# A two-layer relational graph kernel: the sum over duplicate targets as one 512-column product, its halves added on VectorE

### What does this kernel compute?

```python
h = relu(layernorm(x))
def layer(h, basis, comp, loop_w, bias):
    msg = sum(comp[etypes][:, b:b+1] * (h[src] @ basis[b]) for b in range(10)) * enorm
    return segment_sum(msg, dst, num_segments=N) + bias + h @ loop_w
h1 = relu(layer(h, basis1, comp1, loop_w1, bias1))
h2 = relu(layer(h1, basis2, comp2, loop_w2, bias2))
out = x + layernorm(h2 + h) * ln_g + ln_b
```

### Which lines change?

The low part of the messages is put beside the high part, in the second half of `hiB` (columns 256 to 511), where `loB` held it before. The duplicate product is then one product of 512 columns with one load of `same`: its left half is the sum of the high parts, its right half that of the low parts. ScalarE copies the left half into `magg`, and signals `mpart`; VectorE adds the right half onto that copy, and signals `magg`, which the scatter waits for. The rows that the last tiles of the first layer keep in free halves of `hiB` and `loB` change places accordingly. VectorE's tile code of both layers is unrolled: no hardware loop. Two semaphores are merged into `s_list`.

```diff
-            return [hiA, hiB][i // 2][:, i % 2, D:W2]
+            return [hiA[:, i % 2, D:W2], loB[:, i % 2, 0:D]][i // 2]
...
-                        for m in (hiB, loB):
-                            pe.matmul(psT[0][:, kh * P:(kh + 1) * P], m[:, (ET - 2 + i) % 2, kh * P:(kh + 1) * P],
+                        for m in (hiB[:, (ET - 2 + i) % 2, 0:D], hiB[:, (ET - 2 + i) % 2, D:W2]):
+                            pe.matmul(psT[0][:, kh * P:(kh + 1) * P], m[:, kh * P:(kh + 1) * P],
...
                     after(pe, el["magg"], t)
-                    pe.matmul(psS[:, 0:D], same[:, s], hiB[:, s, 0:D], start=True, stop=False)
                     pe.wait_ge(el["mlo"], t + 1)
-                    pe.matmul(psS[:, 0:D], same[:, s], loB[:, s, 0:D], start=False, stop=True).then_inc(el["smm"], 1)
+                    pe.matmul(psS[:], same[:, s], hiB[:, s, :], start=True, stop=True).then_inc(el["smm"], 1)
...
-                    act.activation(magg(l, t), psS[:, 0:D], ACT.Copy).then_inc(el["magg"], 1)
+                    act.activation(magg(l, t), psS[:, 0:D], ACT.Copy).then_inc(el["mpart"], 1)
...
-                    dve.tensor_tensor(loB[:, s, 0:D], msg[:, s], hiB[:, s, 0:D].bitcast(F32), ALU.subtract
+                    dve.tensor_tensor(hiB[:, s, D:W2], msg[:, s], hiB[:, s, 0:D].bitcast(F32), ALU.subtract
                                       ).then_inc(el["mlo"], 1)
+
+                def magg_e(t):
+                    dve.wait_ge(el["mpart"], t + 1)
+                    dve.tensor_tensor(magg(l, t), psS[:, D:W2], magg(l, t), ALU.add).then_inc(el["magg"], 1)
...
                         if here:
                             combine(t, s, 3)
+                        if before and not (l == 1 and t == ET):
+                            magg_e(t - 1)
...
-                looped(dve, 0, ET // TE + 1, 3 if l == 0 else 2, edges)
+                for it in range(ET // TE + 1):
+                    edges(it)
...
                         split_lo(loA[:, k % 2], psT[k % 2], hiA[:, k % 2], W2, c_lo)
+                    if q == -1:
+                        magg_e(ET - 1)
```

More of the change, by code:

```diff
@@ L213, in rgcn_kernel @@
         src_f = sb("src_f", [P, 2])
-        s_fix = sem("s_fix")
-        s_third = sem("s_third")
         psT = [ctx.enter_context(nc.psum_tensor(f"psT{i}", [P, W2], F32)) for i in range(2)]
@@ L254, in rgcn_kernel @@
         n_nmr = [sem(f"n_nmr{i}") for i in range(2)]
-        names = ["tr", "hi", "lo", "mm", "cw", "init", "comb", "msg", "mhi", "mlo", "same", "smm", "magg", "scat", "st"]
+        names = ["tr", "hi", "lo", "mm", "cw", "init", "comb", "msg", "mhi", "mlo", "same", "smm", "mpart", "magg", "scat", "st"]
         names1 = ["stat", "mv", "std", "rstd", "nmr", "z", "wm", "pre", "dup", "dupc", "sidx"]
@@ L713, in combine_duplicates @@
                         pe.wait_ge(el["same"], 2)
-                        pe.wait_ge(s_third, 1)
+                        pe.wait_ge(s_list, 4)
                     pe.wait_ge(el["same"], t + 1)
@@ L719, in combine_duplicates @@
                     if l == 0 and isinstance(t, int) and t == 2:
-                        pe.wait_ge(s_fix, 4)
+                        pe.wait_ge(s_list, 8)
                     after(pe, el["magg"], t)
-                    pe.matmul(psS[:, 0:D], same[:, s], hiB[:, s, 0:D], start=True, stop=False)
                     pe.wait_ge(el["mlo"], t + 1)
-                    pe.matmul(psS[:, 0:D], same[:, s], loB[:, s, 0:D], start=False, stop=True).then_inc(el["smm"], 1)
+                    pe.matmul(psS[:], same[:, s], hiB[:, s, :], start=True, stop=True).then_inc(el["smm"], 1)
                 def loop_product(t, s):
@@ L1202, in same_e @@
                     elif l == 0 and isinstance(t, int) and t == 2:
-                        dve.wait_ge(s_third, 1)
+                        dve.wait_ge(s_list, 4)
                         targets = third[:]
@@ L1265, in _ @@
                     dve.wait_ge(s_turn, 1)
-                    dve.tensor_copy(third[:], psS[:, 2 * P:3 * P]).then_inc(s_third, 1)
+                    dve.tensor_copy(third[:], psS[:, 2 * P:3 * P]).then_inc(s_list, 1)
                 else:
@@ L1292, in edges @@
                                                   dst_f[:, ET - 2 + i % 2:ET - 1 + i % 2], None, ALU.is_equal
-                                                  ).then_inc(s_fix, 1)
+                                                  ).then_inc(s_list, 1)
                         if l == 1 and isinstance(t, int) and t == ET - 4:
```

### What does the profiler show before the change?

One profiled execution on the slowest core, in us unless ns is written; L12 is line 12 of the kernel. 1 busy time (PEld: TensorE's weight loads), 2 busy tenths in 40 slices (PEclk: granted clock), 3 DMA queues, 4 the chain that ended last, 5 costly groups with the idle time before them and its releaser, 6 DMA issues.

```text
span 2283.0 us, 50098 instructions
## 1 busy us (share of the span) xinstructions
PE 2254.2 (99%) x13608; PEld 2011.0 (88%) x13608; DVE 1947.0 (85%) x5821; ACT 1109.6 (49%) x2664; POOL 1279.5 (56%) x1002
## 2 busy tenths in 40 slices
PE   9999999999999999999999999999999999999997
PEld 7788888888888888888888888889999999999997
DVE  7788888888888887777777777779999999999999
ACT  4333333333333332222222222237888888888886
POOL 4222555554444344444444444446888888888887
PEclk9999999999999999999999999999999999999998
DMA  9998777777543344444444445446878788787784
GB/s 324 396 410 274 218 219 224 217 230 219 162 125 89 73 102 93 90 91 90 91 92 90 89 89 140 89 124 239 283 274 286 274 282 282 275 286 274 282 281 159
DMA packets 187652, 452.46 MB, mean 198 GB/s; under 512 B 23864, under 2 KB 95320, under 8 KB 187560
## 3 DMA queue, kind: packets, MB, share of 16 engines
q1 hardware_dynamic: 129432, 373.14, 45.9%
q0 software_dynamic: 50272, 52.68, 16.2%
q10 hardware_dynamic: 7856, 25.69, 3.2%
HBM read 259.02 MB, written 192.42 MB: 198 GB/s over the span
## 4 chain that ended last, share of the span: by engine, by line
PE 64%; DVE 25%; issue 8%; DMA 1%; ACT 1%; SPq 0%; DVEq 0%; POOL 0%; ACTq 0%; POOLq 0%
PE psM L773 57%; DVE cst L1414 6%; DVE dst_row L1388 6%; DVE psM L1379 5%; PE psT L740 3%; DVE dst_row L1397 3%; DVE psS L1423 2%; PE psT L704 2%; PE psS L724 1%; PE psS L722 1%; DVE loB L1080 1%; DVE loA L1080 1%; DVE cnr L1405 1%; DVE cnr L1408 0%; DVE xg L1192 0%
## 5 line engine op out<-in xcount | busy, mean ns | idle before, releaser
L1192 DVE SCALAR_TENSOR_TENSOR xg<-psM,cw,xg 128x256 f32<-128x256 f32 x1568 | 681.2, 476 | 139.9 <-PE psM L773 138.6
L773 PE MATMUL psM<-basis_hi,hiA 128*128 128x512 f32 x1940 | 774.0, 399 | 0.8 <-ACT xg L912 0.7
L773 PE MATMUL psM<-basis_hi,loA 128*128 128x512 f32 x1940 | 757.4, 390 | 0.0
L773 PE MATMUL psM<-basis_lo,hiA 128*128 128x512 f32 x1940 | 756.5, 390 | 0.0
L583 POOL DMA_INDIRECT agg<-magg,sidx x136 | 217.3, 1598 | 507.8 <-ACT magg L947 449.3
L773 PEld LDWEIGHTS psM<-basis_hi,loA 128*128 128x128 f32 x1940 | 364.4, 188 | 78.2
L773 PEld LDWEIGHTS psM<-basis_hi,hiA 128*128 128x128 f32 x1940 | 364.9, 188 | 70.7 <-ACT hiA L935 1.1
L773 PEld LDWEIGHTS psM<-basis_lo,hiA 128*128 128x128 f32 x1940 | 365.4, 188 | 70.1
L912 ACT ACTIVATE xg<-psM,cw 128x256 f32<-128x256 f32 x392 | 165.1, 472 | 430.8 <-PE psM L773 425.5
L638 POOL TENSOR_TENSOR xg<-dst_row,xg 128x512 f32<-128x512 f32 x194 | 252.2, 1300 | 128.2 <-DVE dst_row L1397 128.2
L935 ACT ACTIVATE hiA<-psT 128x256 fp32r<-128x256 f32 x194 | 74.7, 385 | 428.2 <-PE psT L704 428.2
(11 more groups left out here) (156 smaller groups left out, 4473.9 us busy)
## 6 DMA issues: line engine op xcount, KB each, us to landing
agg<-agg_init SPq DMA_DIRECT2D x194, 512.0 KB
xg<-in_x_dram SPq DMA_DIRECT2D x149, 512.0 KB, 5.5
basis_raw<-agg SPq DMA_DIRECT2D x98, 512.0 KB, 6.4
dst_row<-agg SPq DMA_DIRECT2D x98, 512.0 KB, 4.1
out_dram<-xg SPq DMA_DIRECT2D x97, 512.0 KB, 4.8
xg<-in_x_dram ACTq DMA_DIRECT2D x47, 512.0 KB, 4.7
pre_e<-xg SPq DMA_DIRECT2D x98, 128.0 KB, 4.3
xg<-pre_e SPq DMA_DIRECT2D x98, 128.0 KB, 2.6
```

The lines of the kernel that those rows point to most:

```text
L773: last = pe.matmul(psM[b][:], h[:, kh * P:(kh + 1) * P], w[:, kh, b * W2:(b + 1) * W2], start=(n == 0), stop=(n == 3 * KH - 1))
L1192: dve.scalar_tensor_tensor(out=acc[:, s, j], in0=psM[b][:, j * D:(j + 1) * D], scalar=cw[:, s, n + 2:n + 3], in1=acc[:, s, j], op0=ALU.mul ...
```

### What were the times without the change?

| what | value |
|---|---|
| median of 3 runs | 2285.49 us (2285.05 to 2286.19) |
| profiled execution | 2285.25 us, span 2283.0 us |
| TensorE busy | 2254.2 us, 99% of the span |
| VectorE busy | 1947.0 us, 85% |
| ScalarE busy | 1109.6 us, 49% |
| GpSimd busy | 1279.5 us, 56% |
| mean granted TensorE clock | 0.997 of full |

### What did the forecast say?

The prediction took TensorE to bound both edge layers. It summed -2.7 us for the wide product and +1.3 us for later scatters to -1.4 us, forecasting 2284.1 us, between 2280.5 and 2289.

### Faster or slower?

Run time stayed within half a per cent, up by 0.13%.

The changed kernel takes 2288.73 us (median of 22 runs, 2287.48 to 2289.73), the kernel before 2285.61 us in the same comparison. The ratio is 1.0013, with a 95% interval of 1.0008 to 1.0019: 3.1 us slower, where 1.4 us less had been forecast. The profiled execution took 2288.22 us, its span is 2286.1 us, 3.1 us more than before.

What follows compares the result with a forecast made beforehand.

Steps and rivals of the forecast that it cites:

- TensorE bounds both layers: Both edge layers: TensorE busy 200.00 us of 200; only shortening its stream or making it wait can move the end.
- One product of 512 columns for two of 256: TensorE's duplicate product in each tile: the exchange gives back about 0.014 us, 2.7 us over 196 tiles.
- VectorE's add, 0.43 us, fits into the slack: VectorE, each tile: low messages end 0.83 us before the product; with the add still 0.4 us early, so TensorE doesn't wait.
- The slower side: Second layer: add costs 0.95 us, low messages miss slack by 0.12 us, 98 tiles wait, 12 us; slower's chance 0.17.
- Unrolled code is worth nothing: VectorE's tile code: straight code takes away loop overhead, but VectorE is not the limit, so nothing is counted.
- The late scatter: Layer ends: each tile's scatter starts later, behind a 0.88 us pair of combines and the add; 1.3 us allowed in all.

### Why was the prediction wrong?

The main cause of the slower time is that the one 512-column product makes every tile of the second layer 0.033 us longer (7.267 to 7.300 us, 3.05 us over 90 tiles), which eats up the 2.75 us that the first layer gains; the end of the edges and the nodes' stage add 2.6 us, of which 1.4 us are shown to come from the late sums of the last two tiles. With the product cut in two again and all else kept, a second-layer tile took 7.267 us. With the change in the first layer only the kernel took 2282.3 us against 2285.4 before; with it in both, 2288.7 against 2285.6.

- *TensorE bounds both layers, and only its stream can move the end.* Right: after the change too it is busy 200.00 us of 200 in a window in the middle of each layer.
- *One product of 512 columns for two of 256 gives back 0.014 us per tile, 2.7 us in all.* This is the step that failed: the tile became 0.033 us shorter in the first layer and 0.033 us longer in the second, so that both layers' tiles together gave back nothing (-2.75 + 3.05 us). The price was the difference of 0.24 and 0.226 us, of which the first was one pair of starts rounded to 10 ns. In full nanoseconds the exchange gives 2.5 ns per second-layer tile (233.3 to 230.8 ns) and 6 ns per first-layer tile (242.5 to 236.6 ns), about 0.8 us over all tiles. The Trainium skill, "TensorE: Matmul & The Clock Gate", section "Back-to-back issue gap", gives a warm gap of N / 2.4 + 2.5 ns for N columns, as that of an isolated product; an estimate from that page is 2 x 109.2 - 215.8 = 2.5 ns. The trace agrees with this difference in layer 2, but not in layer 1 (6 ns), and not with the gaps themselves: 512 columns take 226.7 ns here, with a weight load for each product.
- *Nothing else of TensorE's stream changes.* Assumed without being said, and wrong by more than the exchange itself. Behind the transposes of every tile the next basis products run slower, in a short pattern (two products, 10 ns lost) or a long one (nine products, 46 ns lost). The change turned the long one into the short one in two of three first-layer tiles and the short into the long one in every second-layer tile. The first layer's gain therefore doesn't confirm the forecast: most of it came from the pattern, and about 0.6 us (an estimate) from the unrolled code.
- *VectorE's add, 0.43 us, fits into the slack.* Right in the steady tiles: it took 0.41 us, and the low messages still came 0.78 us ahead of the product, more than the 0.4 us forecast, as VectorE had waited for ScalarE there anyway. With the add kept but the product cut in two again the tiles took 7.267 us. The slack was exceeded where a side job of 1.7 us falls on VectorE near the end of layer 2; there TensorE waited about 0.4 us once.
- *The slower side: the low messages miss their slack in every tile, 12 us.* Did not happen; the loss came by another way. That the time still fell inside the range, which went up to 2289 us, is luck: what the tiles of one layer gained and those of the other lost nearly cancelled (-2.75 and +3.05 us).
- *Unrolled code is worth nothing.* Not contradicted: alone it measured a ratio of 0.9996 (0.9987 to 1.0006), with 8.020 instead of 8.027 us per first-layer tile and no change in the second layer.
- *The late scatter costs 1.3 us at the two layer ends.* Too small, and worked out from no row: 0.2 us at the turn, 2.6 us at the end. The second-last scatter started 3.4 us later, the last one had to wait for its landing and began at 1536.2 instead of 1530.3 us, and the loads behind it kept VectorE 2.3 us and TensorE 1.8 us waiting. With the last two tiles summed as before, 1.4 us of this were gone: TensorE's wait for the loads fell to 0.4 us, and the last duplicate product, which after the change waits as a whole for the low messages, was in halves again. About 1.1 us remain. The trace has for them the 0.4 us wait named above, some 0.2 us of the last seven tiles' longer period, and the 0.4 us still spent waiting for the loads; no run took these away one by one.

Still open is why TensorE takes the short or the long pattern. The clock granted was 1.00 in both, the trace shows no wait of TensorE in the stretch, and neither fewer waits nor VectorE's unrolled code or add changed it in layer 2; only cutting the product in two did. With the product moved behind the transposes the long pattern stayed, but TensorE's stream then holds the same shapes in the same round, so that run doesn't tell whether the 512 columns right in front of the transposes matter. The shapes alone don't decide: in the first layer of the changed kernel tiles with one and the same stream show both patterns.

### What carries over to other kernels?

In a dense matmul stream a change of a few nanoseconds per tile can't be priced from two starts rounded to 10 ns: take the distance over twenty or forty tiles and divide. Replacing two small products by one wide one gave next to nothing (2.5 to 6 ns), and what moved the time was how the products behind it were spaced; measure each stage of the kernel by its own period, since the same edit went opposite ways in two layers here. A step added behind a result that feeds a chain of dependent transfers is priced at the last link of the chain, where nothing is left to hide it.

### What did the runs show of the hardware?

- The spacing of identical 512-column products behind a pair of transposes had two reproducible patterns: 235, 233, 236, 224, 231, 236, 228, 233, 231 ns and then 226.7, or 233, 231 and then 226.7 ns. In the second layer it came back within 1 ns tile after tile, and in the first layer of the changed kernel it alternated, one long to two short.
- A scatter that adds into memory held the next one, which the code starts only when the one before has landed: the second-last scatter, started at 1528.07 us while four 512 KB loads were being issued (1527.99 to 1530.46 us), let the last one go only at 1536.21 us, 8.1 us later. In the kernel before, started at 1524.71 us, 1.8 us ahead of these loads, it was no hindrance to one 5.5 us later.
- TensorE's idle time at the turn to the nodes' stage didn't settle its clock: behind 1.27 us of idle, with the product cut in two, the granted clock was 0.50 from 1529.87 to 1533.28 us; behind 1.74 us, in the changed kernel, it stayed at 1.00.
